# A linear-attention stage ahead of six local-attention layers: another order of its steps, and feature products over all 128 rows

### What is the reference?

```python
mod = (silu(c) @ wmod).reshape(B, 6, 1, -1)            # sa, ca, ga, sb, cb, gb
ga = (2 * (ga >= 0) - 1) * maximum(abs(ga), 0.25)      # gb alike
h = layernorm(x) * (1 + ca) + sa
q, k, v = heads(h @ Wq.T + bq), heads(h @ Wk.T + bk), heads(h @ Wv.T + bv)   # 16 heads of 8
logits = einsum('bhld,hdf->bhlf', k, W0) - 0.5 * sum(k * k, -1)              # 64 features
alpha = softmax(logits over positions and features)
N, D = einsum('bhlf,bhld->bhfd', alpha, v), sum(alpha, 2)
phi = softmax(einsum('bhld,hdf->bhlf', q, W0), -1)
x = x + ga * ((phi @ N / (phi @ D + 1e-6)) @ Wo.T + bo)
h = layernorm(x) * (1 + cb) + sb
x = x + gb * six_layers(h)          # local attention, window 32, and a gated feed-forward
```

### Which lines change?

Four things are changed in the first stage alone. The lists of all four engines have another order: TensorE computes the modulation rows ahead of the transposes of `h`, the values ahead of the key products, and the query projection among the key products; VectorE and ScalarE follow that. GpSimd computes the gates ahead of the key shifts, and clears `qBD` and makes the tables of the first layer among them. The step `gates` is split into two, of which the second waits for the loaded weights and bias. A feature product contracts over all 128 rows instead of the 64 rows of its half; the other 64 rows of the weights are zeros, so its value is the same.

```diff
--- before.py
+++ after.py
@@ -128,35 +128,36 @@
 
 FIRST = {
     "tensor": [
-        ("mod", 0), ("h_turn", 0), ("h_turn", 1), ("rows", 0), ("proj_k", 0), ("proj_k", 1), ("proj_q", 0),
-        ("k_logits", 0), ("k_logits", 1), ("k_logits", 2), ("k_logits", 3), ("q_logits", 0),
-        ("k_logits", 4), ("k_logits", 5), ("q_logits", 1), ("k_logits", 6), ("k_logits", 7), ("key_norm", 0), ("proj_v", 0),
-        ("q_logits", 2), ("q_turn", 0), ("q_logits", 3), ("q_turn", 1), ("head_max", 0), ("q_logits", 4),
-        ("q_turn", 2), ("head_spread", 0), ("q_logits", 5), ("q_turn", 3), ("k_sum", 0), ("k_sum", 1), ("k_sum", 2),
-        ("q_turn", 4), ("k_sum", 3), ("q_turn", 5), ("k_turn", 0),
-        ("q_num", 0), ("q_num", 1), ("q_back", 0), ("q_back", 1), ("ctx_turn", 0), ("q_back", 2), ("ctx_turn", 1),
-        ("out", 0), ("ctx_turn", 2), ("out", 1), ("out", 2),
+        ("mod", 0), ("rows", 0), ("h_turn", 0), ("h_turn", 1), ("proj_k", 0), ("proj_k", 1), ("proj_v", 0),
+        ("k_logits", 0), ("k_logits", 1), ("k_logits", 2), ("proj_q", 0), ("k_logits", 3), ("k_logits", 4),
+        ("k_logits", 5), ("q_logits", 0), ("k_logits", 6), ("q_logits", 1), ("k_logits", 7), ("key_norm", 0),
+        ("q_logits", 2), ("q_turn", 0), ("q_turn", 1), ("head_max", 0), ("q_logits", 3), ("q_logits", 4),
+        ("head_spread", 0), ("q_logits", 5), ("q_turn", 2), ("q_turn", 3), ("k_sum", 0), ("k_sum", 1), ("k_sum", 2),
+        ("k_sum", 3), ("q_turn", 4), ("q_turn", 5), ("k_turn", 0), ("q_num", 0), ("q_num", 1), ("q_back", 0),
+        ("q_back", 1), ("ctx_turn", 0), ("q_back", 2), ("ctx_turn", 1), ("out", 0), ("ctx_turn", 2), ("out", 1),
+        ("out", 2),
     ],
     "scalar": [
         ("silu", 0), ("h_turn", 0), ("proj_k", 0), ("proj_k", 1), ("k_logits", 0), ("k_logits", 1), ("k_logits", 2),
-        ("k_logits", 3), ("k_exp", 0), ("q_exp", 0), ("k_logits", 4), ("k_exp", 1), ("k_logits", 5), ("k_exp", 2),
-        ("q_exp", 1), ("k_logits", 6), ("k_exp", 3), ("k_logits", 7), ("q_turn", 0), ("q_exp", 2), ("k_exp", 4),
-        ("head_max", 0), ("q_turn", 1), ("q_exp", 3), ("k_exp", 5), ("q_turn", 2), ("q_exp", 4), ("k_exp", 6), ("weights", 0), ("q_turn", 3),
-        ("k_exp", 7), ("q_exp", 5), ("q_turn", 4), ("q_turn", 5), ("k_turn", 0), ("q_num", 0), ("ctx_turn", 0),
-        ("ctx_turn", 1), ("out", 0), ("ctx_turn", 2), ("out", 1), ("out", 2), ("casts", 0),
+        ("k_logits", 3), ("k_logits", 4), ("k_logits", 5), ("k_exp", 0), ("k_logits", 6), ("q_exp", 0), ("k_exp", 1),
+        ("k_logits", 7), ("q_exp", 1), ("k_exp", 2), ("k_exp", 3), ("q_turn", 0), ("k_exp", 4), ("k_exp", 5),
+        ("head_max", 0), ("q_exp", 2), ("q_turn", 1), ("q_exp", 3), ("weights", 0), ("k_exp", 6), ("k_exp", 7),
+        ("q_exp", 4), ("q_turn", 2), ("q_turn", 3), ("q_exp", 5), ("q_turn", 4), ("k_turn", 0), ("q_turn", 5),
+        ("q_num", 0), ("ctx_turn", 0), ("ctx_turn", 1), ("out", 0), ("ctx_turn", 2), ("out", 1), ("out", 2),
+        ("casts", 0),
     ],
     "vector": [
-        ("stats", 0), ("silu", 0), ("h_norm", 0), ("mod", 0), ("h_turn", 1), ("rows", 0), ("proj_q", 0),
-        ("k_max", 0), ("k_max", 1), ("k_max", 2), ("k_max", 3), ("q_logits", 0), ("k_max", 4),
-        ("k_max", 5), ("q_logits", 1), ("k_max", 6), ("k_max", 7), ("all_max", 0), ("q_logits", 2), ("proj_v", 0),
-        ("head_max", 0), ("q_logits", 3), ("head_spread", 0), ("q_logits", 4), ("q_logits", 5), ("k_sum", 0), ("k_turn", 0), ("q_num", 1), ("q_back", 0),
+        ("stats", 0), ("silu", 0), ("mod", 0), ("h_norm", 0), ("rows", 0), ("h_turn", 1), ("k_max", 0), ("k_max", 1),
+        ("proj_q", 0), ("k_max", 2), ("k_max", 3), ("proj_v", 0), ("k_max", 4), ("k_max", 5), ("q_logits", 0),
+        ("k_max", 6), ("q_logits", 1), ("k_max", 7), ("all_max", 0), ("q_logits", 2), ("head_max", 0), ("q_logits", 3),
+        ("head_spread", 0), ("q_logits", 4), ("q_logits", 5), ("k_sum", 0), ("k_turn", 0), ("q_num", 1), ("q_back", 0),
         ("q_back", 1), ("q_back", 2), ("out", 0), ("out", 1), ("out", 2),
     ],
     "gpsimd": [
-        ("zeros", 0), ("h_root", 0), ("zeros", 1), ("proj_k", 0), ("k_shift", 0), ("k_shift", 1), ("k_shift", 2),
-        ("k_shift", 3), ("k_shift", 4), ("k_shift", 5), ("k_shift", 6), ("k_shift", 7),
-        ("weights", 0), ("weights", 1), ("weights", 2), ("weights", 3), ("gates", 0), ("zeros", 2),
-        ("tables", 0), ("out", 0), ("out", 1),
+        ("zeros", 0), ("h_root", 0), ("zeros", 1), ("gates", 0), ("k_shift", 0), ("k_shift", 1), ("proj_k", 0),
+        ("k_shift", 2), ("zeros", 2), ("k_shift", 3), ("k_shift", 4), ("k_shift", 5), ("k_shift", 6), ("tables", 0),
+        ("k_shift", 7), ("weights", 0), ("weights", 1), ("weights", 2), ("weights", 3), ("gates", 1), ("out", 0),
+        ("out", 1),
     ],
 }
 
@@ -277,7 +278,7 @@
                         vext[:, i].rearrange("p g (k c) -> p g k c", k=2),
                         comb[:, i].rearrange("p (g k) -> p g k", k=2).unsqueeze(3).broadcast_to([P, HP, 2, DH1 + 1]),
                         ALU.mult).then_inc(vw_ready, 1)
-                elif kind == "gates":
+                elif kind == "gates" and i == 0:
 
                     gates = modr[:, 0::3]
                     tr.emptied(pool, "rows", 0)
@@ -291,6 +292,7 @@
                     nc.gpsimd.tensor_scalar(mag[:], mag[:], 0.25, None, ALU.max).then_inc(gate_steps, 1)
                     pool.wait_ge(gate_steps, 5)
                     nc.gpsimd.tensor_tensor(gates, mag[:], sgn[:], ALU.mult).then_inc(gate_steps, 1)
+                elif kind == "gates":
                     pool.wait_ge(gate_steps, 6)
                     pool.wait_ge(in_rf, 16)
                     pool.wait_ge(in_b, 16)
@@ -565,8 +567,8 @@
                         tr.emptied(pe, "proj_q", 0)
                     lr.free(pe, kind, i)
 
-                    own, src = slice(64 * c, 64 * c + 64), kT if kind == "k_logits" else qT
-                    nc.tensor.matmul(lr.bank(kind, i)[:], src[own, t * P:(t + 1) * P], w0bd[own, c * HALF:(c + 1) * HALF],
+                    src = kT if kind == "k_logits" else qT
+                    nc.tensor.matmul(lr.bank(kind, i)[:], src[:, t * P:(t + 1) * P], w0bd[:, c * HALF:(c + 1) * HALF],
                                      start=True, stop=True).then_inc(lr.full, 1)
                 elif kind == "q_turn":
                     pe.wait_ge(q_exped, i + 1)
```

### Where does the old version spend its time?

One profiled execution on the slowest core, in us unless ns is written; L12 is line 12 of the kernel. 1 busy time (PEld: TensorE's weight loads), 2 busy tenths in 40 slices (PEclk: granted clock), 3 DMA queues, 4 the chain that ended last, 5 costly groups with the idle time before them and its releaser, 6 DMA issues.

```text
span 417.2 us, 11109 instructions; the slowest of 8 cores (411.2 to 417.2 us)
## 1 busy us (share of the span) xinstructions
PE 375.8 (90%) x3886; PEld 266.0 (64%) x3886; DVE 320.6 (77%) x743; ACT 318.2 (76%) x620; POOL 259.4 (62%) x282
## 2 busy tenths in 40 slices
PE   4999865889999999999999999999999999997863
PEld 2355423467776677767667676776667677765763
DVE  3554455878988889898898989888888989889423
ACT  1545324668988989898898989898898989888661
POOL 5432934757866587766677585785758776575500
PEclk9955867989999999999999999999999999999989
DMA  8920000254153351443523435316235131221400
GB/s 196 346 97 2 1 2 2 55 175 96 34 158 104 69 171 39 105 163 78 161 64 74 170 95 146 88 46 195 69 86 155 34 77 37 69 59 46 96 8 7
DMA packets 18199, 38.33 MB, mean 92 GB/s; under 512 B 4960, under 2 KB 6496, under 8 KB 17376
## 3 DMA queue, kind: packets, MB, share of 16 engines
q1 hardware_dynamic: 18144, 37.61, 32.7%
HBM read 19.31 MB, written 0.20 MB: 47 GB/s over the span
## 4 chain that ended last, share of the span: by engine, by line
PE 63%; DVE 9%; issue 8%; POOL 6%; ACT 1%; DVEq 0%; POOLq 0%
PE pH L1084 13%; PE pT L1134 9%; PE pT L1147 8%; PE pT L1093 8%; PE pT L1172 6%; PE pH L1107 5%; PE pT L1117 4%; PE pT L1084 3%; PE pT L1182 3%; POOL ts L818 3%; DVE den L1004 2%; POOL ts L812 2%; DVE xn L1029 1%; PE pT L1165 1%; PE pT L1077 1%
## 5 line engine op out<-in xcount | busy, mean ns | idle before, releaser
L812 POOL TENSOR_TENSOR ts<-u 128x512 f32<-128x512 f32 x72 | 91.2, 1276 | 39.6 <-DVE u L982 39.6
L818 POOL TENSOR_TENSOR ts<-ts,rs 128x512 f32<-128x512 f32 x72 | 75.1, 1044 | 44.2 <-DVE rs L972 41.6
L1084 PE MATMUL pH<-w,xT 128*128 128x512 f32 x144 | 74.3, 624 | 0.6 <-ACT xT L864 0.6
L824 POOL TENSOR_TENSOR pr<-pr,den 128x512 f32<-128x512 f32 x36 | 37.6, 1045 | 30.0 <-DVE den L1007 30.0
L979 DVE TENSOR_TENSOR u<-pH,tab 128x512 f32<-128x512 f32 x72 | 48.9, 679 | 4.4 <-ACT sq L871 4.4
L871 ACT ACTIVATE sq<-pH 128x512 f32<-128x512 f32 x72 | 39.3, 594 | 16.5 <-PE pH L1084 16.1
L1107 PEld LDWEIGHTS pH<-kT,qBD 128*64 128x64 f32 x1152 | 38.1, 142 | 18.9 <-issue 10.9
L982 DVE TENSOR_TENSOR u<-pH,tab 128x512 f32<-128x512 f32 x72 | 48.8, 678 | 0.0
L1134 PEld LDWEIGHTS pT<-pBD,vp 128*64 128x64 f32 x1152 | 37.3, 140 | 15.6 <-issue 15.3
L854 ACT ACT_TABLE_LOAD x35 | 44.9, 1283 | 0.6
L1107 PE MATMUL pH<-kT,qBD 128*64 128x64 f32 x1152 | 43.1, 230 | 2.4 <-ACT qBD L898 2.1
(11 more groups left out here) (164 smaller groups left out, 679.8 us busy)
## 6 DMA issues: line engine op xcount, KB each, us to landing
vp<-vb SPq DMA_DIRECT2D x276, 64.0 KB, 2.0
w<-in_Wqkv SPq DMA_DIRECT2D x6, 1536.0 KB, 6.8
ffn<-in_ffn SPq DMA_DIRECT2D x6, 537.0 KB, 6.6
wo<-in_Wo SPq DMA_DIRECT2D x6, 512.0 KB, 5.8
rows<-in_rows SPq DMA_DIRECT2D x6, 192.0 KB, 4.7
att<-in_att SPq DMA_DIRECT2D x1, 640.0 KB, 8.5
consts<-in_consts SPq DMA_DIRECT2D x1, 576.0 KB, 9.2
att<-in_att SPq DMA_DIRECT2D x1, 384.0 KB, 6.0
```

The lines of the kernel that those rows point to most:

```text
L812: nc.gpsimd.tensor_tensor(ts[:, h, j], u1[:, h, j], u2[:, h, j], ALU.add).then_inc(added[i], 1)
L818: nc.gpsimd.tensor_tensor(part, part, bcast(rs[:, h, 8 * j:8 * j + 8], DH), ALU.mult)\
L1084: nc.tensor.matmul(ring.bank(kind, m, i)[:], xT[:, l % 2, t * P:(t + 1) * P], w[:, l % 2, c * HALF:(c + 1) * HALF], start=True, stop=True) ...
```

### What were the times without the change?

| | |
|---|---|
| Time, median of 3 runs | 420.32 us (419.3 to 464.48) |
| The profiled execution | 418.97 us |
| Its span, slowest core | 417.2 us (cores: 411.2 to 417.2 us) |
| Busy, share of the span | PE 90%, PEld 64%, DVE 77%, ACT 76%, POOL 62% |
| Granted TensorE clock, mean of that core | 0.946 |

### Faster or slower?

Faster: a run takes 2.9% less time than it did.

The changed kernel took 407.83 us (median of 4 runs, 407.06 to 457.1), the kernel before beside it 420.16 us (median of 4). The ratio is 0.9707, 95% interval 0.9681 to 0.9733: 12.3 us faster, 3.8 us more than the 8.5 us forecast, and inside the range of 407 to 419 us.

What follows compares the result with a forecast made beforehand. The prediction took TensorE at half clock to bound the longer half of the first stage. From 420.3 us, 8 us by the clock and 1 us in the tail, less 0.5 us for waits, gave 411.8 us, range 407 to 419 us.

Steps and rivals of the forecast that it cites:

- TensorE at half speed bounds the stage, full rows give 8 us by the clock, and the new orders cost 0.5 us in waits: First stage, to about 54 us: TensorE bounds the longer half at 1.2 GHz; full clock gives 8 us, new orders' waits cost 0.5.
- Full-row products hold the clock: First-stage feature products: over all rows they hold 2.4 GHz, halving transposes and sums; VectorE and GpSimd then set the pace.
- The price of full rows: First-stage feature products: neighbours cannot overlap, 0.9 to 1.0 us each at full clock, some 5 us more TensorE work for 14.
- The row product delays the key products by 1.5 us: First stage, TensorE: the row product ahead of the transposes delays the key products by about 1.5 us.
- The tail gives about 1 us: End of first stage: GpSimd's tables and clearing move out from ahead of the roots, bringing about 1 us.
- The layers take all of it over: First layer's start: the layers take over the whole gain of the stage, since nothing else feeds their start.
- The strongest way to the slower side: First stage: clock falls anyway, products without overlap take 2 us each; stage loses 3 us, kernel takes 423 us.
- the clock's term: First stage: full clock brings the query numerators from 45.90 to near 38 us, a gain of 8 us.

### Why the time was right and the reason only in part

The main cause of the measured 12.3 us is the new order of the steps, not the full-row products. With the new orders and products on the 64 rows of their half the kernel took 410.5 us, 8.2 us less than the 418.7 us of the kernel before on the same chip; with the full-row products in the old orders it took 415.6 and 417.5 us, 1.2 to 3.1 us less. The whole change took 407.8 us, beside 420.2 us. So the full rows bring little alone and some 3 us more on top of the orders (ratio to the kernel before 0.983 with the orders alone, 0.971 with both). Taken away from the change one at a time, the new lists of TensorE, ScalarE and VectorE left 412.7 us, and the new list of GpSimd 411.5 to 413.3 us (both beside 420.0 us for the kernel before). The parts don't add up one by one, since a path made shorter alone uncovers the other.

The metric takes the slowest core, and there the gain was larger than the stage's 7.4 us in the median. The slowest core of before needed 32.7 us from its first key product to the query numerators, at half clock for some 24 us of them. Three others, whose clock fell near 20 us as well (0.51 to 0.72 from 20 to 23 us), were at half clock for 17 us and needed 29.6 us; the last four, at 1.00 to 28 us at least, were at half clock for 10 us and needed 28.4 to 28.6 us. In the layers, which the change does not touch, the median core took 2.5 us less, but the slowest core of each kernel the same.

Point by point, as the prediction had it:

- **TensorE at half speed bounds the stage, full rows give 8 us by the clock, and the new orders cost 0.5 us in waits.** This is the step that failed. It was read from the one core shown, the slowest, and half clock hid two limits right beneath the first: ScalarE and VectorE waiting for each other, and GpSimd's list. The first stood in the trace of that core already (who waits <- for what: us in total, times, longest; 13 to 44 us):

```profile
ACT phi L345 <- DVE phi L440: 5.0, 4, 1.6
DVE mk L429 <- ACT lg L336: 4.2, 5, 1.2
```

  In the kernel before, on a core whose clock was still up, TensorE had little to do (core 5, by stretch; us, busy of PE, PEld, DVE, ACT, POOL, granted clock, DMA share, GB/s):

```profile
25.00:28.00 3.00, 1.02 (x6) 0.70 (x7) 2.48 (x7) 1.15 (x2) 1.04 (x2) 1.00 0.01 4
```

  With full rows in the old order a core whose clock held 1.00 to 43 us still had TensorE busy for only 1.95 and then 1.35 of 3 us between 25 and 31 us, while ScalarE waited 5.8 us for VectorE's query subtractions and VectorE 4.7 us for ScalarE's copies.

  On the slowest core the clock did carry much by the numerators. With full rows in the old order the cores whose clock held came to them 26.2 to 26.5 us behind the first key product, some 6.4 us sooner than the slowest core of before, where 8 us was forecast. In the median, though, that run shortened this way only from 29.1 to 26.8 us; and from the numerators to the layers it took 10.6 us, 2 us more than before, as GpSimd's list now ended last. The new orders brought the way down to 21.4 us. At full clock in both, the order of TensorE, ScalarE and VectorE is worth 4.7 us (26.15 us with the three old lists put back, on the one core that kept its clock, against 21.44 us); with the falls of the clock that came with the old lists on the other seven cores it is 6.8 us in the median. And the numerators came at 34.8 us on the slowest core, not near 38.
- **Full-row products hold the clock.** Half right. With them the granted clock is 1.00 from 13 us to the start of the layers on all cores of the change; with half-row products in the same order it fell to 0.50 on all eight. But with half-row products each computed twice, which keeps TensorE busier (3.00 of 3 us from 28 to 31 us, where the change has 1.84), it held at 1.00 on all eight too: half rows do not bring the clock down by themselves. And with full rows it fell on five of eight cores in the old order, and on seven of eight with only GpSimd's list new, so the order of the steps has its part in the clock as well. The Trainium skill, page "TensorE: Matmul & The Clock Gate", section "Part 1: The HAM clock gate", says that the chip's activity window runs free of the kernel's start, so that the moment of a clock change differs from run to run; the trace agrees in so far as one program lost the clock near 20 us on four cores and near 29 us on the other four.
- **The price of full rows.** I put 0.9 to 1.0 us on a product; three took 2.74 us, 0.86 us from one to the next. Against 0.52 us for a half-row product that is 4.8 us for the 14, as forecast. It did not show in the time, as TensorE has slack in the new order (1.84 of 3 us busy from 28 to 31 us). The Trainium skill, same page, section "Part 3: Packing small matmuls", says that products in different row groups run at the same time; the trace of before agrees, with four half-row products in 2.07 us.
- **The row product delays the key products by 1.5 us.** Right in size: the first key product started at 12.4 us before and at 14.1 us after, median of the cores; with TensorE's, ScalarE's and VectorE's lists put back it was 12.7 us.
- **The tail gives about 1 us.** Right in size for the kernel before, where the way from the numerators to the layers shrank from 8.5 to 7.6 us on the slowest core; the reason was off. With GpSimd's old list in the otherwise changed kernel this way was 11.3 us, 3.7 us longer, of which 1.2 us were given back ahead of the numerators. And it was not the clearing and the tables: with both put back behind the weights the way stayed 7.6 us. What is left between these two runs is the gates. Their six steps on the modulation rows take 4.8 us and moved ahead of the first key shift, where GpSimd had only waited. (The square of the keys, 1.0 us, changed its place as well, but among the key shifts, and both runs reach the numerators 20.2 us behind the first key product.)
- **The layers take all of it over.** Right on the slowest core: 362.8 us from the first layer operation to the end before, 362.95 us after. That the two agree is luck in part: the layers took 360.0 to 363.3 us on the cores before and 359.0 to 363.0 us after, by how long the clock was low in them, and the slowest core was a slow one both times.
- **The strongest way to the slower side** was a clock that falls all the same, with 423 us. With full rows in the old orders it did fall on five of the cores, for about 3.4 us, and even so the kernel, with 415.6 and 417.5 us, was not slower than before. A fall as long as the one of before did not come with full rows, so the price of 3 us stays untested.

So 8.5 us was forecast where 12.3 us came: the clock had 8 us of the sum, and the orders of three lists stood in it as a cost of 0.5 us, though the orders carry most. That the time still fell into the range is luck in part, as the clock's term was too high and the orders' too low.

### What carries over to other kernels?

A stretch in which one engine is full at half clock looks bound by it; before giving the clock the whole difference, find a core or a stretch at full clock and see what the engines wait for there, above all two in-order lists that pass work to and fro. When a stage is made faster, add up each engine's work that has no reader yet: here some 12.7 us of GpSimd work behind the weights turned into the path that ends last. Where the metric is the slowest of eight cores, compare the marks of all cores, and count from an event inside the kernel (here the first key product) so that late loads don't pass for effects.

### What did the runs show of the hardware?

- The busy share of a stretch does not tell the clock: 0.50 with 3.00 of 3 us busy (kernel before, 28 to 31 us), 1.00 with 1.84 of 3 us (kernel after, the same stretch), 1.00 with 1.35 of 3 us (full rows in the old order). What the chip counts stays open here.
- The untouched layers took 358.8 to 363.4 us over all cores and kernels, and the time goes with how long TensorE stood at half clock in their first 40 us and in their last 45 us; in between it was at full clock on every core. The first 40 us, in the kernel before on core 2 (362.8 us in the layers), and in the kernel after on core 6 (362.95 us) and on core 0 (360.3 us):

```profile
54.40:94.40 40.00, 31.50 (x215) 18.22 (x216) 27.80 (x55) 20.40 (x45) 20.55 (x19) 0.79 0.22 62
```

```profile
42.35:82.35 40.00, 31.83 (x239) 18.19 (x240) 29.19 (x57) 21.83 (x47) 21.93 (x20) 0.83 0.23 53
```

```profile
42.50:82.50 40.00, 31.32 (x248) 18.75 (x249) 30.05 (x58) 22.48 (x50) 22.86 (x21) 0.87 0.25 64
```

  Cores at 0.91 in this stretch took 358.8 to 359.2 us, and cores at 0.79 took 362.5 to 362.9 us. A change of 2 us in the stage ahead can be hidden or doubled by this. With clearing and tables last the stage ended 0.8 us earlier in the median and the layers took 2.5 us longer. On three of its cores the first 40 us were at 0.83 (361.8 to 361.9 us). On the other five they were at 0.87 as on core 0 above, but the clock was low for longer near the end, and the layers took 362.7 to 363.2 us. The last 45 us of core 5 of that kernel, and of core 0 of the kernel after:

```profile
361.10:406.10 45.00, 31.65 (x363) 26.13 (x362) 21.69 (x63) 25.23 (x44) 13.57 (x16) 0.86 0.15 38
```

```profile
357.80:402.80 45.00, 31.47 (x379) 25.74 (x377) 23.00 (x67) 26.65 (x48) 15.00 (x18) 0.96 0.18 44
```

  Why the clock falls there on some cores and not on others is not shown.
